# Attention with a normalized sum on one core: scores eleven bursts ahead, q and k split by another engine

**Profiler page.** How to read it: one execution, slowest core, us unless ns; L and a number is a source line. 1 busy time by engine, 2 the same in 40 slices (tenths; PEclk the granted TensorE clock), 3 DMA queues, 4 the chain that set the end, 5 groups by cost and what they waited for, 6 DMA issues and landing times.

```text
span 173.0 us, 3272 instructions
## 1 busy us (share of the span) xinstructions
PE 166.1 (96%) x1248; PEld 106.3 (61%) x1248; DVE 128.1 (74%) x256; ACT 104.8 (61%) x180; POOL 72.0 (42%) x66
## 2 busy tenths in 40 slices
PE   7899999999999999999999999999999999999970
PEld 7688889989888887444545645454564454343550
DVE  1449395988798885778789969978996899244553
ACT  4667407687698761877955867886586588002220
POOL 0799990633605420041040734280072055918143
PEclk9999999999999999999999999999999999999999
DMA  5999782500340142306025034304501201221111
GB/s 158 318 392 406 207 297 61 138 0 4 70 114 0 26 101 75 111 20 162 0 46 139 0 118 116 72 2 118 126 4 61 61 0 66 61 78 44 61 66 61
DMA packets 9344, 17.13 MB, mean 99 GB/s; under 512 B 1264, under 2 KB 2672, under 8 KB 9328
## 3 DMA queue, kind: packets, MB, share of 16 engines
q1 hardware_dynamic: 9184, 16.72, 32.0%
q10 hardware_dynamic: 144, 0.20, 0.3%
HBM read 10.62 MB, written 2.10 MB: 73 GB/s over the span
## 4 chain that ended last, share of the span: by engine, by line
PE 92%; DMA 2%; DVE 2%; SPq 1%; ACT 1%; issue 0%; DVEq 0%
PE acc L453 29%; PE scores L370 28%; PE acc L438 16%; PE scores L385 6%; PE acc L480 4%; PE scores L332 3%; PE acc L464 3%; PE acc L385 3%; DMA x_nodes<-xn 2%; DVE stats L761 1%; PE scores L464 1%; SPq L252 0%; DVE y L756 0%; DVE moments L768 0%; PE scores L480 0%
## 5 line engine op out<-in xcount | busy, mean ns | idle before, releaser
L556 ACT ACTIVATE probs<-scores,neg_max 128x1024 f32<-128x1024 f32 x64 | 71.5, 1117 | 38.3 <-DVE neg_max L659 38.3
L659 DVE TENSOR_REDUCE neg_max<-scores 128x1 f32<-128x1024 f32 x64 | 75.0, 1217 | 11.2 <-PE scores L370 11.2
L453 PE MATMUL acc<-probs,ax_scaled 128*64 128x512 f32 x224 | 51.5, 597 | 0.0
L453 PEld LDWEIGHTS acc<-probs,ax_scaled 128*64 128x64 f32 x224 | 14.9, 137 | 26.2 <-issue 25.9
L831 POOL TENSOR_TENSOR ax_scaled<-ax,recip 128x512 f32<-128x512 f32 (+2 forms) x8 | 7.5, 936 | 48.0 <-DVE recip L676 38.8
L370 PE MATMUL scores<-qk_high,k_high 64*128 64x512 f32 x64 | 27.0, 421 | 0.0
L370 PE MATMUL scores<-qk_high 64*128 64x512 f32 x64 | 26.9, 421 | 0.0
L370 PE MATMUL scores<-qk_high,qk_low 64*128 64x512 f32 x64 | 24.9, 389 | 0.0
L370 PE MATMUL scores<-qk_low,qk_high 64*128 64x512 f32 x64 | 24.9, 389 | 0.0
L370 PE MATMUL scores<-qk_low,k_high 64*128 64x512 f32 x64 | 24.9, 389 | 0.0
L370 PE MATMUL scores<-qk_high,k_low 64*128 64x512 f32 x64 | 24.9, 389 | 0.0
(11 more groups left out here) (79 smaller groups left out, 253.6 us busy)
## 6 DMA issues: line engine op xcount, KB each, us to landing
adj_raw<-adjT SPq DMA_DIRECT2D x5, 512.0 KB, 6.5
x_nodes<-xn SPq DMA_DIRECT2D x8, 256.0 KB, 5.1
x_half<-xT SPq DMA_DIRECT2D x8, 256.0 KB, 2.9
k_high<-qk_high SPq DMA_DIRECT2D x16, 128.0 KB, 2.3
k_low<-qk_low SPq DMA_DIRECT2D x16, 128.0 KB, 2.4
x_own<-x_rows SPq DMA_DIRECT2D x8, 256.0 KB, 2.6
out<-normed SPq DMA_DIRECT2D x7, 256.0 KB, 2.0
early_raw<-adj_early SPq DMA_DIRECT2D x8, 192.0 KB, 4.8
```

The source lines that it names most:

```text
L453: last = nc.tensor.matmul(acc[rows(h), b % 2, :], ax_scaled[:, b % 2, j, :], probs[:, b % HEAD, j, h * BANK:(h + 1) * BANK], start=(j == 0 ...
L556: nc.scalar.activation(probs[:, par, j, :], buffer_of(j)[:, :, :].rearrange("p h m -> p (h m)"), ACT.Exp, bias=neg_max[:, par, j:j + 1], a ...
L659: nc.vector.tensor_reduce(neg_max[:, batch % HEAD, j:j + 1], buffer_of(j)[:, :, :].rearrange("p h m -> p (h m)"), AX_X, ALU.max, negate=Tr ...
```

**Old kernel.**

| | before |
|---|---|
| time, median of 3 runs | 175.53 us (175.18 to 175.57) |
| profiled execution: its time, its span | 174.84 us, 173.0 us |
| TensorE busy | 166.1 us (96%) |
| VectorE busy | 128.1 us (74%) |
| ScalarE busy | 104.8 us (61%) |
| GpSimd busy | 72.0 us (42%) |
| granted TensorE clock, mean | 0.998 |
| share of TensorE in the chain that ended last | 92% |

**Computes.**

```python
Q = jnp.einsum('bnc,oc->bno', x, Wq) + bq
K = jnp.einsum('bnc,oc->bno', x, Wk) + bk
V = jnp.einsum('bnc,oc->bno', x, Wv)
score = jnp.einsum('bnc,bmc->bnm', Q, K)
score = jax.nn.softmax(score, axis=1)
score = jnp.einsum('bnm,mc->bnc', score, adj)
out = jnp.einsum('bnm,bmc->bnc', score, V)
return _layernorm(x + out, axis=-1)
```

**Modification.** The probabilities move from three buffers of eight chunks to a ring of 29 chunks. Eleven score bursts instead of nine precede the first aggregation, and behind each of the first ten stands half an adj group of 12 products. q and k of batches 1 to 7 are written by ScalarE to one SBUF tile, with the bias; GpSimd makes both the high and the low part from it, which VectorE and ScalarE made before. The tile of x that GpSimd splits has one buffer instead of two. Batch 0 is split as before. The aggregation bursts are 3, 3 and 2 chunks for every batch; before, only for batch 0.

```diff
...
-HEAD = 3
+RING = 29
+KEPT = 4
...
-LATER_ADJ = ((3, 0, 24), (4, 0, 12), (4, 12, 24), (5, 0, 14), (5, 14, 24), (6, 0, 12), (6, 12, 24), (7, 0, 24))
+LATER_ADJ = tuple((group, first, first + 12) for group in range(EARLY_ADJ, NCH) for first in (0, 12))
...
 SCORE_BURSTS = (range(0, 2), range(2, 5), range(5, 8))
-AGG_BURSTS = (range(0, 2), range(2, 5), range(5, 8))
-FIRST_AGG_BURSTS = (range(0, 3), range(3, 6), range(6, 8))
+AGG_BURSTS = (range(0, 3), range(3, 6), range(6, 8))
+ALL_BURSTS = [(batch, i) for batch in range(B) for i in range(len(SCORE_BURSTS))]
+AHEAD = len(LATER_ADJ) + 1
...
-        def agg_bursts(b):
-            return FIRST_AGG_BURSTS if b == 0 else AGG_BURSTS
+        def place(b, j):
+            return (b * NCH + j) % RING
...
-                if batch >= 2:
-                    sp.wait_ge(x_split, batch - 1)
-                sp.dma_start(x_half[:, batch % 2, :], xT[batch]).then_inc(x_landed[batch % 2], 16)
+                if batch > 0:
+                    sp.wait_ge(x_split, batch)
+                sp.dma_start(x_half[:, :], xT[batch]).then_inc(x_landed[batch % 2], 16)
...
             double_k(3)
+            load_x(5)
             load_x_own(0)
             for b in range(LAST):
-                if b + HEAD + 2 < B:
-                    load_x(b + HEAD + 2)
+                if b + 4 < B:
+                    double_k(b + 4)
+                if b + 6 < B:
+                    load_x(b + 6)
...
                 elif j == 3 and batch + 1 < B:
-                    pe.wait_ge(qk_split, (batch + 1) * HALVES + HALVES)
+                    pe.wait_ge(qk_moved, (batch + 1) * HALVES)
...
-            for b in range(HEAD):
-                for i in range(BURSTS):
-                    score_burst(b, i)
-                    if b * BURSTS + i < len(LATER_ADJ):
-                        adj_times_x(*LATER_ADJ[b * BURSTS + i])
+            for n in range(AHEAD):
+                score_burst(*ALL_BURSTS[n])
+                if n < len(LATER_ADJ):
+                    adj_times_x(*LATER_ADJ[n])
...
-                scored = b + HEAD <= B
+                scored = AHEAD + b * BURSTS - 1 < len(ALL_BURSTS)
...
-                    if b + HEAD < B:
-                        score_burst(b + HEAD, i)
+                    n = AHEAD + b * BURSTS + i
+                    if n < len(ALL_BURSTS):
+                        score_burst(*ALL_BURSTS[n])
...
+            def move_qk(batch, h):
                 act.wait_ge(projected, batch + 1)
                 if batch > 1:
-                    act.wait_ge(scores_ready, (batch - 1) * NCH)
-                nc.scalar.activation(qk_high[:, batch % 2, h, :], projection(batch)[:, h, :], ACT.Identity,
-                                     bias=bias[:, h:h + 1]).then_inc(qk_rounded, 1)
+                    act.wait_ge(qk_split, batch * HALVES)
+                nc.scalar.activation(qk_raw[:, h, :], projection(batch)[:, h, :], ACT.Identity,
+                                     bias=bias[:, h:h + 1]).then_inc(qk_moved, 1)
...
+                n = batch * NCH + j
+                if n >= RING:
+                    b, chunk = divmod(n - RING, NCH)
+                    burst = [chunk in chunks for chunks in AGG_BURSTS].index(True)
+                    act.wait_ge(aggregated, b * BURSTS + burst + 1)
+                elif n >= RING - LATER:
+                    act.wait_ge(adj_split, n - (RING - LATER) + 1)
...
-            for b in range(HEAD):
-                for i in range(BURSTS):
-                    maxima(b, i)
-                    if i == 0:
-                        split_next_qk(b)
-                    if b == 1 and i == 0:
-                        reciprocals(0)
-                    if b * BURSTS + i < len(LATER_ADJ):
-                        group, _, end = LATER_ADJ[b * BURSTS + i]
-                        if end == 24:
-                            copy_ax(group)
+            for n in range(AHEAD):
+                maxima(*ALL_BURSTS[n])
+                if n == BURSTS:
+                    reciprocals(0)
+                if n < len(LATER_ADJ):
+                    group, _, end = LATER_ADJ[n]
+                    if end == 24:
+                        copy_ax(group)
...
-                    if b + HEAD < B:
-                        maxima(b + HEAD, i)
+                    n = AHEAD + b * BURSTS + i
+                    added = b - 1 if i == 0 and b > 0 else None
+                    if n < len(ALL_BURSTS):
+                        maxima(*ALL_BURSTS[n], added)
+                    elif added is not None:
+                        residual(added)
                     if i == 0:
-                        split_next_qk(b + HEAD)
+                        reciprocals(b + 1)
...
-                        reciprocals(b + 1)
...
+            def split_qk(batch):
+                par = batch % 2
+                pool.wait_ge(qk_moved, batch * HALVES)
+                if batch > 1:
+                    pool.wait_ge(scores_ready, (batch - 1) * NCH)
+                nc.gpsimd.tensor_copy(qk_high[:, par, :, :], qk_raw[:, :, :]).then_inc(qk_rounded, HALVES)
+                pool.wait_ge(qk_rounded, batch * HALVES + HALVES)
+                nc.gpsimd.tensor_tensor(qk_low[:, par, :, :], qk_raw[:, :, :], bits(qk_high[:, par, :, :]),
+                                        ALU.subtract).then_inc(qk_split, HALVES)
...
                 if k == PROJECT_AT - 1:
                     split_weights()
                     split_x(0)
+            split_x(1)
             split_adj(3)
-            split_x(1)
             split_adj(4)
+            split_qk(1)
+            split_x(2)
             split_adj(5)
-            split_x(2)
+            split_qk(2)
+            split_x(3)
             split_adj(6)
-            split_x(3)
             split_adj(7)
+            split_qk(3)
             split_x(4)
+            split_x(5)
             divide_ax(0)
+            split_qk(4)
...
             for b in range(LAST):
-                if b + HEAD + 2 < B:
-                    split_x(b + HEAD + 2)
                 if b + 1 < LAST:
                     divide_ax(b + 1)
                 if b > 0:
                     center(b - 1)
                     normalize(b - 1)
+                if b + 5 < B:
+                    split_qk(b + 5)
+                if b + 6 < B:
+                    split_x(b + 6)
...
-    nc = bacc.Bacc("TRN2", target_bir_lowering=False, num_devices=1)
+    nc = bacc.Bacc("TRN2", target_bir_lowering=False, num_devices=1, dynamic_dma_scratch_size=1024)
...
```

More of the change, by code:

```diff
@@ L76, in gnn_resnorm_kernel @@
         w_qk_low = sb("w_qk_low", [P, P], F32R)
-        x_half = sb("x_half", [P, 2, BANK])
+        x_half = sb("x_half", [P, BANK])
         x_high = sb("x_high", [P, BANK], F32R)
@@ L84, in gnn_resnorm_kernel @@
         qk_low = sb("qk_low", [P, 2, HALVES, BANK], F32R)
+        qk_raw = sb("qk_raw", [P, HALVES, BANK])
         k_high = sb("k_high", [P, 2, BANK], F32R)
@@ L93, in gnn_resnorm_kernel @@
         ax_scaled = sb("ax_scaled", [P, 2, NCH, C])
-        neg_max = sb("neg_max", [P, HEAD, NCH])
-        sums = sb("sums", [P, HEAD, NCH])
+        neg_max = sb("neg_max", [P, KEPT, NCH])
+        sums = sb("sums", [P, KEPT, NCH])
         recip = sb("recip", [P, 2, NCH])
@@ L108, in gnn_resnorm_kernel @@
         idle_mark = sb("idle_mark", [P, 2])
-        sb("to_phase", [P, 72])
+        sb("to_phase", [P, 56])
         LATER = NCH - EARLY_ADJ
@@ L122, in gnn_resnorm_kernel @@
             x_nodes = load_tile("x_nodes", [P, NCH, B * C])
-            load_tile("unused", [P, HEAD * NCH * N - 3 * EARLY - NCH * B * C - LATER * NCH * P])
+            load_tile("unused", [P, RING * N - 3 * EARLY - NCH * B * C - LATER * NCH * P])
             adj_raw = load_tile("adj_raw", [P, LATER, NCH * P])
-        probs = sb("probs", [P, HEAD, NCH, N])
+        probs = sb("probs", [P, RING, N])
         with ExitStack() as parts:
@@ L170, in gnn_resnorm_kernel @@
         qk_rounded = sem("qk_rounded")
+        qk_moved = sem("qk_moved")
         exp_done = sem("exp_done")
@@ L300, in _ @@
             double_k(3)
+            load_x(5)
             load_x_own(0)
             for b in range(LAST):
-                if b + HEAD + 2 < B:
-                    load_x(b + HEAD + 2)
+                if b + 4 < B:
+                    double_k(b + 4)
+                if b + 6 < B:
+                    load_x(b + 6)
                 load_x_own(b + 1)
-                if b + HEAD + 1 < B:
-                    double_k(b + HEAD + 1)
                 if b > 0:
@@ L450, in aggregate @@
                         pe.wait_ge(residual_added, b - 1)
-                for j in agg_bursts(b)[i]:
+                for j in AGG_BURSTS[i]:
                     for h in range(HALVES):
                         last = nc.tensor.matmul(acc[rows(h), b % 2, :], ax_scaled[:, b % 2, j, :],
-                                                probs[:, b % HEAD, j, h * BANK:(h + 1) * BANK],
```

(85 more changed lines are left out.)

**Predicted.** TensorE, busy for 96% of the span, was taken to bound the kernel with unchanged work. Two excursions saved at 0.30 us each gave 175.53 - 0.6, rounded to 174.9 us, with a range of 173.9 to 176.1.

**Effect.** New time over old: 1.0048, so close to no change.

The changed kernel took 176.19 us (median of 10 runs, 175.39 to 176.68) beside 175.24 us (174.75 to 175.76) for the kernel before: a ratio of 1.0048, 95% interval 1.0032 to 1.0065. It is 0.84 us (by the ratio) to 0.95 us (by the medians) slower. The profiled execution took 175.90 us, its span is 174.1 us (before 173.0).

The account below looks back on a forecast made before the run.

Parts of the forecast that it names:

- The saving that was forecast: TensorE's changes between scores and aggregation: 13 score bursts instead of 15 stand between aggregations, saving 2 x 0.30 = 0.6 us.
- The price of one such excursion: An aggregation burst between two score bursts on TensorE costs about 0.08 + 0.10 + 0.12 = 0.30 us.
- I let these cancel: TensorE's short delays inside bursts shrink with VectorE's load; a short new one may appear behind the first burst; net zero.
- VectorE already keeps up: Relieving VectorE of the q and k subtractions wins nothing by itself; no gain counted.
- The rival named, GpSimd's queue late for batches 6 and 7: GpSimd's queue delays those batches' scores by about 1 us each, ending at 176.9 us; chance of slower by over 0.2%: 0.20.
- The count of about 1 us of room: GpSimd's split for batches 6 and 7, behind centering and normalizing an earlier batch, has only about 1 us left.

**Why the prediction was wrong.**

The forecast was 0.6 us faster, 174.9 us with a range of 173.9 to 176.1; measured were 0.8 to 0.95 us slower and 176.19 us, just outside.

- **Main cause: the new order of the bursts makes TensorE wait for exponentials.** With the old order put back and GpSimd's split kept, the kernel took 174.75 us beside 175.04 for the kernel before (ratio 0.9986, interval 0.9969 to 1.0003), where the whole change has 1.0048. With the new order and the old split it took 178.80 us (1.0208). Between the same points of the program in TensorE's timeline, and without work that merely changed places, the new order lost 0.63 us among the adj pieces and 1.46 us over the next three batches, and won 0.79 at the end.
- **The saving that was forecast came, by subtraction.** Two bursts of aggregation fewer between bursts of scores were to give 0.6 us. The last stretch is 0.79 us shorter, of which 0.24 is an old stop that moved: 0.55 us remain, and no run tested them alone. The Trainium skill, in "TensorEngine Tiling (Array Packing)", section "Tiling Modes", says that a change of tiling mode drains TensorE. The steps of 0.32 to 0.34 us on the way in and out, where 0.23 is usual, agree with it, and the adj pieces, which keep the scores' shape, have none; but a stop inside a burst of scores leaves a step of 0.33 us as well. The price of one such excursion, 0.30 us, was a little low: it set a burst of 8 against the recorded length of one of 40 (8.75 us), which from start to next start takes 8.58, and took 0.24 for the usual step. By starts it comes to 0.35.
- **The step that failed** is "I let these cancel". It set short delays inside bursts, which were to shrink with VectorE's load, against a new one behind the first burst, and gave none of them a size. They grew: some 0.9 us among the adj pieces (0.3 before), of which the expected one behind the first burst is 0.5; stops of 0.31 us at the fifth chunk of three batches (one such stop before, at another chunk); and 0.76 us in the last batch (0.24 before). TensorE is busy 96% of the span in both profiles, so that share was no evidence that it does not wait. What the count left out is the gap that each score burst has ahead of it, filled by aggregation. Before, the aggregation of 2 chunks stood from batch 1 on together with the product with Wv of 0.93 us, and each gap was 2.7 us. Now that product stands with an aggregation of 3, and the gaps are 3.6, 2.7 and 1.9. The fifth chunk of a batch can start only when the exponential of the second has freed its PSUM tile. Behind a gap of 1.9 us TensorE comes to that chunk at 86.82 us, before ScalarE is through an exponential, the copies of q and k and another exponential (83.50 to 86.87). With half of that copy left out, the three stops vanished and the kernel took 175.49 us. The sign was there to be read: the kernel before had one gap of 1.9 us, the very one from which the forecast took its price, and a stop of 0.31 us stood right behind it (82.10 to 82.52).
- **No single part of the order is the whole of it.** With the gaps made even at eleven bursts ahead the same stops vanished, and 0.49 us came back in batch 0, which has no product with Wv ahead of it: 176.02 us. With VectorE's residual (x added to a finished batch) moved behind the maxima, the stop of the last batch went from a step of 0.88 us to 0.27 and the total hardly moved (176.03). With 18 adj products instead of 12 behind the first burst, the stops went to the third burst (176.74). A wait that is moved turns up at the next short gap; or TensorE comes sooner to the next place, where the chain of maxima and exponentials is late too. Which part of the order would have to be mended together with which, to keep the saving, stays open.
- **"VectorE already keeps up", so that relieving it wins nothing by itself**, held in the old order: with GpSimd's split alone the kernel was 0.25 us faster, which is within the interval. In the new one it did not: with the split back on VectorE, TensorE waited for it, in steps of 0.9 us, and GpSimd's split is worth 2.6 us there.
- **The rival named, GpSimd's queue late for batches 6 and 7**, did not happen in the changed kernel: TensorE does not wait there for the key halves that DMAs double behind GpSimd's split. The count of about 1 us of room was fair: they landed 0.75 us ahead of batch 6's first scores (111.14 for 111.89) and 0.96 ahead of batch 7's (126.32 for 127.28). The one wait for them, 0.22 us with even gaps at batch 6, came with a transfer that took 0.7 us longer.

**What to carry to other kernels.**

When bursts of a busy engine are regrouped, write down the gap ahead of each dependent burst, and look at the shortest, not the mean: will the chain of the other engines be through by the time the busy engine comes to the first chunk that needs it? Here a gap of 1.9 us beside two of 2.7 and 3.6 was part of a loss greater than what two saved changes of shape gave. Look for stops by the distance of starts: a matmul engine that is "96% busy" hid 2 us of them. And move a stop only with its successors in view. Three edits that moved work around a stop (the residual, the adj products, the gaps) gave back much or all of the gain at another place; the one that made the chain itself shorter, by leaving out half of the copy, kept 0.6 to 0.7 of 0.9 us.

**What the runs showed of the hardware.**

- A stop of TensorE costs more than its wait: the first step after one was 0.33 to 0.34 us and not 0.23, whether the wait was 0.05 us (with the residual moved) or 0.65 (in the changed kernel's last batch), the same 0.1 us as after a change from aggregation to scores.
- GpSimd rounds 128x1024 elements in 1.04 us and subtracts in 2.39. VectorE's two subtractions, which GpSimd's one replaces, took 1.41 us for the same elements, but from PSUM. The Trainium skill, in "GPSIMD Engine Reference", section "4.1 Engine selection", says that GpSimd has no port to PSUM. No run here tried GpSimd on PSUM: in the changed kernel ScalarE copies q and k to SBUF first, 1.26 us for both halves.
- One instruction in GpSimd's program that waits holds all behind it: with ten bursts ahead, the split of a batch needed much later held up the first aggregation by 2.6 us of idle TensorE.
